# Flamingo block on eight cores: queries projected in two parts with a bank each, and the last value unit moved ahead of the small network

## The chip, the cores and the metric

The kernel runs on all 8 cores of one Trainium2 chip, one batch element per core. The metric is the device time of the slowest core in microseconds, median over runs. Lines are those of the kernel before (L195 is line 195). TensorE is PE in the profile and its weight loads PEld, VectorE is DVE, ScalarE is ACT, GpSimd is POOL, and the queue of SyncE that issues the transfers is SP.

## The reference, cut to what matters

```
x = x + tanh(g_xattn[0]) * attention0(layernorm(x), ctx)      # 16 heads of 32, 100 queries, 722 keys
x = x + tanh(g_ffn[0])   * ternary_ffn(layernorm(x))          # weights rounded to -1, 0, 1; 512 -> 2048 -> 512
x = x + tanh(g_xattn[1]) * attention1(layernorm(x), ctx, ctx) # see below
x = x + tanh(g_ffn[1])   * mixture(layernorm(x))              # 8 experts, 24 rows each, 512 -> 2048 -> 512

attention1: scores = Q K^T / sqrt(32)
    feats  = [mean(scores), mean(max(scores)), mean(var(softmax(scores)))]   # three numbers per head
    log_t  = clip(w3 gelu(w2 gelu(w1 feats + b1) + b2) + b3)                 # the small network
    out    = softmax(Q K^T / (2 exp(log_t))) V                               # then the output projection
```

So the second attention needs a full pass over its scores, only to get three numbers per head. A small network of three matrix products makes a temperature per head out of them, and only then can the weighted sum over the values start.

## The kernel before, in words

The work has two stages, `trunk_stage` (both attentions and the ternary network) and `mixture_stage` (the eight experts). A barrier of all engines stands between them. Each engine's instructions are written out by hand in one function per engine, and each engine runs its own in order, so the order of the work is the order in those functions, with semaphores between engines.

Keys and values of both attentions come from the same context. They are computed in 28 units of 12 products (4 chunks of the contracted width by 3 parts of a split into high and low halves). Key units are 362 columns wide and value units 512. Units of the second attention have no deadline until that attention, so they serve as filling between steps of other work on TensorE (`unit`, L471). Unit `u` after the first keys writes PSUM bank 6 or 7 in turn (`unit_bank`, L348), waits until unit `u - 2` was copied out (`unit_left`, L351), and ScalarE copies a value unit out (`values_out`, L687). `V1 + 5` is the last value unit of the second attention; it covers the last 82 keys.

Queries of a layer: VectorE normalises, TensorE transposes (L184), ScalarE copies (L189), TensorE projects with 16 products into one bank (L195), and VectorE scales, adds the bias and writes `QM` for all 16 heads in one instruction (L201). `QM` has 4 chunks of 4 heads. The scores of a head read one chunk of `QM` and occupy 32 rows of the array, so the heads of a chunk can run side by side.

First attention: scores of two heads, then 11 products of filling, eight times (L551). Head `h` uses the pair of banks `h % 3`, so head 0 has banks 0 and 1, and head 2 has banks 4 and 5. VectorE takes the largest score of every row (L881).

Second attention: scores of head `h` go to the pair of banks `h % 4` (L340, L620). VectorE takes the maxima (L985), ScalarE the exponentials and their sums (L793), and the squares are shared between VectorE (L976) and ScalarE (L787). After head 2, VectorE also sums queries and keys (L991 to L996); after head 4 it scales the small network's weights (L1000). When all heads are done, TensorE transposes the maxima (L633) and starts the last value unit: 4 of its products ahead of the small network's first layer (L636 to L639), 2 after it, 2 after the second layer (L642), 4 after the third (L645). ScalarE applies the two Gelu functions (L800, L802), loads the table of the exponential (L803), takes the exponential (L805) and then copies the last value unit out (L806). VectorE turns that into scaled queries (L1024 to L1031). TensorE then needs those and the value copies (L648) for eight rounds of scores, exponentials and weighing (L649 to L656; `scores` starts with L235).

SP issues the transfers in the order of its own function. The experts' weights are 96 pieces of 1 MB in a ring of 22 places. In the trunk, pieces 13 to 17 wait until all 28 units are computed (L437), piece 18 waits for the place of the second query weights, which is free after the projection (`released`, L359). In the mixture, each further piece waits until the piece in its place is used up (L1083).

## Time and profile before

| | |
|---|---|
| median of 3 runs | 482.2 us (481.84 to 482.31) |
| the profiled execution's own time | 482.32 us |
| span of its slowest core (core 1), first to last instruction | 480.3 us |
| spans of the eight cores | 471.7 to 480.3 us |
| TensorE busy on core 1 | 399.9 us (83%) |
| VectorE busy | 155.3 us (32%) |
| ScalarE busy | 153.6 us (32%) |
| transfers of the experts' weights in the chain that ended last | 34% of the span |

The profiled time lies 2.0 us above the span of the slowest core. The stages on core 1: first attention until about 114 us, the ternary network until 144, the second attention until 220, the mixture from 222 to the end. The busy shares are means over stages with different limits.

### The profile page before, as it was taken

The page shows a single profiled execution, that of the slowest core. Times are in us where ns is not written, and L with a number is a line of the kernel's source. Part 1 is how long each engine was busy: PE and PEld are TensorE (multiplying, and loading weights), DVE is VectorE, ACT ScalarE, POOL GpSimd, SP SyncE. Part 2 cuts the span into 40 slices and gives each one's busy share as a digit, 9 for nine tenths or more (in the row PEclk, how much of TensorE's full clock was granted, in tenths as well). Part 3 has the DMA queues.
Part 4 walks back from the last instruction along what each step waited for, and adds up shares of the span by engine and source line. Part 5 has one row for each costly group of instructions (what it writes and reads, how often), then busy time and mean ns, then how long its engine had stood idle before and what let it go on. Part 6 is the DMA issues. An engine that isn't in the chain of part 4 may idle for free.

```text
span 480.3 us, 7521 instructions; the slowest of 8 cores (471.7 to 480.3 us)
## 1 busy us (share of the span) xinstructions
PE 399.9 (83%) x3189; PEld 238.5 (50%) x3189; DVE 155.3 (32%) x295; ACT 153.6 (32%) x248; POOL 7.6 (2%) x30
## 2 busy tenths in 40 slices
PE   3979998978797878894699999978979789779793
PEld 3975657756376445772355454434324325324440
DVE  2345587756552994123311111101001010010010
ACT  4383464855652684243121221110101101101110
POOL 1000000000001000002000000000000000000000
PEclk9999799999898655788589999966576576675787
DMA  8696254467499601942499999999999999999991
GB/s 207 232 348 230 89 186 167 151 168 251 159 316 338 249 1 41 316 175 93 172 299 320 353 337 343 349 345 338 319 346 342 339 350 348 343 329 334 342 352 70
DMA packets 19452, 124.67 MB, mean 260 GB/s; under 512 B 3084, under 2 KB 3220, under 8 KB 4700
## 3 DMA queue, kind: packets, MB, share of 16 engines
q1 hardware_dynamic: 19420, 124.20, 76.2%
q8 instruction: 25, 0.41, 0.3%
q14 instruction: 7, 0.06, 0.1%
HBM read 123.99 MB, written 0.20 MB: 259 GB/s over the span
## 4 chain that ended last, share of the span: by engine, by line
DMA 34%; PE 16%; DVE 1%; SPq 1%; ACT 1%; issue 1%
DMA ring<-in_moe_gate 27%; PE moe_gu L1144 7%; DMA ring<-in_moe_down 7%; PE moe_fb L1167 5%; PE moe_rb L1144 1%; SPq L1380 1%; PE moe_yb L1144 1%; PE moe_ob L1182 1%; PE moe_gu L1128 1%; PE moe_yb L1116 0%; PE moe_fb L1136 0%; DVE work L1269 0%; PE moe_rb L1111 0%; ACT KT L1221 0%; DVE best L1268 0%
## 5 line engine op out<-in xcount | busy, mean ns | idle before, releaser
L1144 PE MATMUL moe_gu<-ring,xe 128*32 128x512 f32 x512 | 87.5, 768 | 13.8 <-DMA ring<-in_moe_gate 11.2
L1167 PEld LDWEIGHTS moe_fb<-both,KT 128*128 128x128 f32 x512 | 72.7, 226 | 35.4 <-issue 34.1
L1291 DVE COPY KT<-moe_gu 128x512 f32<-128x512 f32 x32 | 22.1, 692 | 199.9 <-PE moe_gu L1144 199.9
L1167 PE MATMUL moe_fb<-both,KT 128*128 128x24 f32 x512 | 76.0, 300 | 0.5 <-ACT KT L1227 0.5
L1227 ACT COPY KT<-moe_gu 128x512 f32<-128x512 f32 x32 | 18.6, 586 | 114.7 <-PE moe_gu L1144 114.7
L489 PE MATMUL trunk_big<-w,ctxT 128*128 128x512 f32 (+1 forms) x144 | 43.0, 447 | 0.0
L1144 PEld LDWEIGHTS moe_gu<-ring,xe 128*32 128x32 f32 x512 | 13.4, 122 | 48.8 <-issue 47.8
L489 PEld LDWEIGHTS trunk_big<-w,ctxT 128*128 128x128 f32 (+1 forms) x144 | 27.6, 201 | 10.9 <-issue 5.0
L1144 PE MATMUL moe_rb<-ring,hT 128*32 128x512 f32 x128 | 21.8, 759 | 8.7 <-DMA ring<-in_moe_down 7.7
L1144 PE MATMUL moe_yb<-ring,hT 128*32 128x512 f32 x128 | 21.8, 758 | 8.0 <-DMA ring<-in_moe_down 8.0
L1233 ACT ACTIVATE sg<-moe_fb 128x96 f32<-128x96 f32 x32 | 8.0, 250 | 58.6 <-PE moe_fb L1167 58.6
L249 ACT ACTIVATE work<-trunk_big 128x1200 f32<-128x1200 f32 x16 | 18.7, 1170 | 24.0 <-PE trunk_big L241 24.0
L699 ACT ACTIVATE tern<-ring,neg_round 128x2048 fp8e4<-128x2048 f32 x12 | 23.9, 1998 | 6.7 <-DVE ring L849 6.7
L513 PE MATMUL trunk_big<-ctxT,w 128*128 128x362 f32 x96 | 18.2, 356 | 8.1 <-ACT ctxT L665 8.1
L627 PE MATMUL trunk_big<-KT,QM 32*100 32x361 f32 x64 | 19.8, 721 | 2.8 <-ACT work L793 2.0
L513 PEld LDWEIGHTS trunk_big<-ctxT,w 128*128 128x128 f32 x96 | 17.9, 211 | 8.1 <-issue 8.1
L486 PE MATMUL trunk_big<-ctxT,w 128*128 128x362 f32 (+1 forms) x96 | 19.2, 340 | 0.0
L881 DVE TENSOR_REDUCE tops<-trunk_big 100x1 f32<-100x722 f32 x16 | 14.1, 905 | 12.0 <-PE trunk_big L536 11.9
L793 ACT ACTIVATE work<-trunk_big,tops 100x722 f32<-100x722 f32 x16 | 13.6, 855 | 12.3 <-DVE tops L985 12.3
L266 PE MATMUL trunk_big<-work,V 128*32 128x100 f32 (+1 forms) x384 | 12.7, 268 | 4.8 <-ACT work L249 4.6
L486 PEld LDWEIGHTS trunk_big<-ctxT,w 128*128 128x128 f32 x96 | 15.5, 188 | 2.0 <-issue 1.1
L274 DVE RECIPROCAL rden<-trunk_big 128x100 f32<-128x100 f32 x8 | 6.3, 782 | 31.5 <-PE trunk_big L266 31.5
(192 smaller groups left out, 408.5 us busy)
## 6 DMA issues: line engine op xcount, KB each, us to landing
ring<-in_moe_gate SPq DMA_DIRECT2D x32, 1024.0 KB, 31.8
ring<-in_moe_up SPq DMA_DIRECT2D x32, 1024.0 KB, 32.4
ring<-in_moe_down SPq DMA_DIRECT2D x32, 1024.0 KB, 32.1
ring<-in_ffn SPq DMA_DIRECT2D x12, 1024.0 KB, 8.5
ring<-in_kv SPq DMA_DIRECT2D x3, 1024.0 KB, 16.9
ring<-in_wq SPq DMA_DIRECT2D x2, 1024.0 KB, 11.7
ring<-in_wo SPq DMA_DIRECT2D x2, 1024.0 KB, 12.5
ring<-in_ctx SPq DMA_DIRECT2D x4, 361.0 KB, 7.2
```

Of the source, the lines that this page charges most:

```text
L249: self.nc.scalar.activation(self.S.ET[:, n % 2].rearrange("p g t q -> p g (t q)"), self.banks[:, :, 0:CHUNKS * NQ], ACT.Exp).then_inc(self ...
L486: last = nc.tensor.matmul(bank[:, 0:cols.stop - cols.start], w[:, sw, i * D + o * P:i * D + (o + 1) * P], ctxT[:, sc, i, cols], start=star ...
L489: last = nc.tensor.matmul(bank[0:SIZES[g], :], ctxT[:, sc, i, g * P:g * P + SIZES[g]], w[:, sw, i * D:(i + 1) * D], start=start, stop=stop)
L513: last = nc.tensor.matmul(unit_bank(u)[:, 0:cols.stop - cols.start], W[0][:, sw, i * D + o * P:i * D + (o + 1) * P], ctxT[:, sc, i, cols], ...
L627: last = nc.tensor.matmul(head_banks(h)[0:NQ, half, 0:KHALF], S.QM[r:r + DH, c, 0, :], KT1[r:r + DH, c, half * KHALF:(half + 1) * KHALF], ...
L699: nc.scalar.activation(tern[:, n, k, :], piece("f", 4 * n + k), ACT.Sign, bias=S.neg_round[:], saturate=False).then_inc(tern_ready, 1)
L793: nc.scalar.activation(S.junk[0:NQ, n % NE_BUF, :].rearrange("p (s k) -> p s k", s=2), head_banks(n)[0:NQ, :, 0:KHALF], ACT.Exp, bias=S.to ...
L881: nc.vector.tensor_reduce(S.tops[0:NQ, h // HPC, h % HPC, 0:1].unsqueeze(2), bank[0:NQ, :, 0:KHALF], axis=AXY, op=ALU.max, negate=True).th ...
L1144: last = nc.tensor.matmul(bank[t * ST:(t + 1) * ST, :], operand(t), w[:, t * BANK:(t + 1) * BANK], start=start, stop=stop)
L1167: last = nc.tensor.matmul(fb[:, p % 2, at:at + CAP], parts[:, 2 * (p % 2) + k, t * P:(t + 1) * P], both[:], start=True, stop=True)
L1227: nc.scalar.copy(parts[:, 2 * (p % 2), :], gu[:, 2 * p % 3, :]).then_inc(gate_out, 1)
L1291: nc.vector.tensor_copy(parts[:, 2 * (p % 2) + 1, :], gu[:, (2 * p + 1) % 3, :]).then_inc(up_out, 1)
```

## The change: what it does

Three edits.

1. The projection of the queries is cut in two parts, for both layers: part 0 is the first chunk of 128 outputs (heads 0 to 3, 4 of the 16 products), part 1 the other three chunks (12 products). Each part has a PSUM bank of its own, its own increment of `q_mm`, and its own copy on VectorE with its own increment of `q_out`. In the first attention both parts run one behind the other (banks 1 and 5), and head 0 waits for part 0's copy only, head 2 for part 1's. In the second attention part 0 runs (bank 5), then the scores of heads 0 to 2, then part 1 (bank 7), and head 3 waits for its copy. VectorE makes the second copy after the work of head 2.
2. In the second attention VectorE's sums of queries and keys move from head 2 to head 5.
3. The last value unit takes bank 0, and waits for the exponentials of 13 heads in place of a copy of an earlier unit. Nine of its products run ahead of the transposes of the maxima, three behind them, and none between the products of the small network. ScalarE copies it out between the two Gelu functions.

The release of the two places of the query weights counts two increments per layer.

```diff
+QUERY_PARTS = range(0, 1), range(1, DC)
...
-    def project(self, pe, layer, bank, wq):
-        pe.wait_ge(self.xnT_ready, layer + 1)
-        for o in range(DC):
+    def project(self, pe, layer, part, bank, wq):
+
+        if part == 0:
+            pe.wait_ge(self.xnT_ready, layer + 1)
+        for o in QUERY_PARTS[part]:
...
-    def queries_out(self, dve, layer, bank):
-        dve.wait_ge(self.q_mm, layer + 1)
...
+    def queries_out(self, dve, layer, part, bank):
+        first, end = QUERY_PARTS[part].start, QUERY_PARTS[part].stop
+        dve.wait_ge(self.q_mm, 2 * layer + part + 1)
...
+        LAST_VALUES = V1 + KC - 1
+
         def unit_bank(u):
-            return big[:, u if u < V0 else 6 + u % 2, :]
+            return big[:, u if u < V0 else 0 if u == LAST_VALUES else 6 + u % 2, :]
...
-                    ("wq", 0): (Q.q_mm, 1), ("wq", 1): (Q.q_mm, 2), ("wo", 0): (T0.y_mm, 1), **{("f", n): (tern_ready, n + 1) for n in range(12)}}
+                    ("wq", 0): (Q.q_mm, 2), ("wq", 1): (Q.q_mm, 4), ("wo", 0): (T0.y_mm, 1), **{("f", n): (tern_ready, n + 1) for n in range(12)}}
...
                     if first == 0:
-                        pe.wait_ge(*unit_left(u - 2))
+                        if u == LAST_VALUES:
+                            pe.wait_ge(first_exp, NH - SETS + 1)
+                        else:
+                            pe.wait_ge(*unit_left(u - 2))
...
-                Q.project(pe, 0, big[:, 1, :], piece("wq", 0))
+                Q.project(pe, 0, 0, big[:, 1, :], piece("wq", 0))
+                pe.wait_ge(*unit_left(5))
+                Q.project(pe, 0, 1, big[:, 5, :], piece("wq", 0))
...
+                    if h == 2:
+                        pe.wait_ge(Q.q_out, 2)
...
-                Q.project(pe, 1, tb[:, 1, :], piece("wq", 1))
-                pe.wait_ge(Q.q_out, 2)
+                Q.project(pe, 1, 0, tb[:, 1, :], piece("wq", 1))
+                pe.wait_ge(Q.q_out, 3)
                 pe.wait_ge(*unit_left(V1 - 1))
                 for h in range(NH):
                     c, r = h // HPC, DH * (h % HPC)
                     if h == 3:
+                        pe.wait_ge(*unit_left(V1 + 3))
+                        Q.project(pe, 1, 1, unit_bank(V1 + 3), piece("wq", 1))
                         pe.wait_ge(*unit_left(V1 + 4))
+                        pe.wait_ge(Q.q_out, 4)
...
+                unit(LAST_VALUES, 0, 9)
                 pe.wait_ge(max1_ready, NH + 1)
                 pe.wait_ge(first_exp, NH)
                 T1.transpose_tops(tops1)
-                unit(V1 + 5, 0, 4)
+                unit(LAST_VALUES, 9)
...
-                unit(V1 + 5, 4, 6)
                 pe.wait_ge(h1_act, 1)
...
-                unit(V1 + 5, 6, 8)
                 pe.wait_ge(h2_act, 1)
...
-                unit(V1 + 5, 8)
                 pe.wait_ge(tops_out, 1)
...
                 nc.scalar.activation(S.hid1[:], mb[0:DM, 0:NH], ACT.Gelu, bias=S.b1_col[:]).then_inc(h1_act, 1)
+                values_out(LAST_VALUES)
                 act.wait_ge(h2_mm, 1)
...
                 nc.scalar.activation(S.inv_t[:].rearrange("p c g -> p (c g)"), S.log_t[:], ACT.Exp, scale=-1.0).then_inc(inv_ready, 1)
-                values_out(V1 + 5)
...
-                Q.queries_out(dve, 0, big[:, 1, :])
+                Q.queries_out(dve, 0, 0, big[:, 1, :])
+                Q.queries_out(dve, 0, 1, big[:, 5, :])
...
-                Q.queries_out(dve, 1, tb[:, 1, :])
-                dve.wait_ge(Q.q_out, 2)
+                Q.queries_out(dve, 1, 0, tb[:, 1, :])
                 for h in range(NH):
+                    if h == 3:
+                        Q.queries_out(dve, 1, 1, unit_bank(V1 + 3))
                     dve.wait_ge(score1_mm, h + 1)
...
-                    if h == 2:
-
+                    if h == 5:
+                        dve.wait_ge(Q.q_out, 4)
                         link(nc.vector.tensor_reduce(S.qsum[:], S.QM[:, :, 0, :], axis=AX, op=ALU.add))
```

## Rows read from the trace of the kernel before

**Rows 1.** The chain that ended last, core 1: start us, us, what.

```profile
439.46 31.98 DMA ring<-in_moe_down
```

**Rows 2.** Page, 40 slices of 12 us: tenths of the transfer engines' time.

```profile
DMA  8696254467499601942499999999999999999991
```

**Rows 3.** SP's queue, core 1, first piece that waits for a used place.

```profile
238.40 0.33 SPq L1380 DMA_DIRECT2D ring<-in_moe_gate  x1
```

**Rows 4.** Span and granted clock of core 6.

```profile
core 6: 471.7 us, clock 0.820
```

**Rows 5.** SP's queue, core 6, the same piece as in rows 3.

```profile
229.73 0.33 SPq L1380 DMA_DIRECT2D ring<-in_moe_gate  x1
```

**Rows 6.** Timeline, core 1, queries of the first attention: start us, us, instruction.

```profile
31.28 3.71 PE L195 MATMUL trunk_big<-xnT,ring 128*128 128x100 f32 x32
35.03 0.57 DVE L201 SCALAR_TENSOR_TENSOR QM<-trunk_big,cols 128x400 f32<-128x400 f32 x1 [4.07 <-PE trunk_big L195]
35.75 1.47 PE L536 MATMUL trunk_big<-KT,QM 32*100 32x361 f32 x8 [0.76 <-DVE QM L201]
```

**Rows 7.** Timeline, core 1, queries and first heads of the second attention.

```profile
148.61 5.42 PE L195 MATMUL trunk_big<-xnT,ring 128*128 128x100 f32 x32 [1.16 <-ACT xnT L189]
154.07 0.57 DVE L201 SCALAR_TENSOR_TENSOR QM<-trunk_big,cols 128x400 f32<-128x400 f32 x1 [7.32 <-PE trunk_big L195]
154.69 1.50 PE L627 MATMUL trunk_big<-KT,QM 32*100 32x361 f32 x16 [0.67 <-DVE QM L201]
156.26 2.54 DVE L985 TENSOR_REDUCE tops<-trunk_big 100x1 f32<-100x722 f32 x3 [1.62 <-PE trunk_big L627]
...
159.54 0.57 DVE L991 TENSOR_REDUCE qsum<-QM 128x4 f32<-128x400 f32 x1
...
160.75 0.91 DVE L985 TENSOR_REDUCE tops<-trunk_big 100x1 f32<-100x722 f32 x1
```

**Rows 8.** Windows, core 1: us, busy of PE, PEld, DVE, ACT, POOL, PEclk, DMA, GB/s.

```profile
149.00:150.00 1.00, 1.00 (x8) 1.00 (x7) 0.00 (x0) 0.00 (x0) 0.00 (x0) 0.57 0.93 336
...
152.00:153.00 1.00, 1.00 (x9) 1.00 (x9) 0.00 (x0) 0.00 (x0) 0.00 (x0) 0.72 1.14 336
...
160.70:170.00 9.30, 9.22 (x25) 4.77 (x23) 9.27 (x20) 6.73 (x16) 0.00 (x0) 0.50 0.36 148
...
196.00:197.00 1.00, 1.00 (x24) 0.83 (x20) 0.00 (x0) 0.00 (x0) 0.00 (x0) 0.54 0.94 295
```

**Rows 9.** Timeline, core 1, end of the heads and the small network.

```profile
171.53 5.07 PE L627 MATMUL trunk_big<-KT,QM 32*100 32x361 f32 x13
...
179.84 0.90 PE L216 MATMUL trunk_big<-ident,tops 100*128 100x100 f32 x4 [3.25 <-ACT work L793]
...
180.44 2.01 PE L489 MATMUL trunk_big<-w,ctxT 128*82 128x512 f32 x4
...
182.83 0.38 PE L639 MATMUL trunk_big<-varr,w_scaled 100*64 100x16 f32 x2
...
184.21 0.61 PE L642 MATMUL trunk_big<-hid,w2T 64*128 64x16 f32 x2
...
184.85 0.27 ACT L802 ACTIVATE hid<-trunk_big,b_col 64x16 f32<-64x16 f32 x1 [1.34 <-PE trunk_big L642]
185.14 1.28 ACT L662 ACT_TABLE_LOAD   x1
...
186.94 0.22 ACT L805 ACTIVATE inv_t<-log_t 128x16 f32<-128x16 f32 x1 [0.31 <-DVE log_t L1021]
...
188.26 0.32 DVE L223 SCALAR_TENSOR_TENSOR top_parts<-top_high,lower,QMs 128x100 fp32r<-128x100 f32 x1
...
189.07 0.62 PE L235 MATMUL trunk_big<-top_parts,ones_r 32*128 32x300 f32 x4 [0.72 <-ACT V L690]
```

**Rows 10.** Timeline, core 1, first instruction of rounds 2 and 3 of the second attention.

```profile
196.17 0.62 PE L235 MATMUL trunk_big<-top_parts,ones_r 32*128 32x300 f32 x4
...
198.95 0.41 PE L235 MATMUL trunk_big<-top_parts,ones_r 32*128 32x300 f32 x4 [0.22 <-ACT work L249]
```

More of the change, by code:

```diff
@@ L197, in project @@
         last.then_inc(self.q_mm, 1)
-    def queries_out(self, dve, layer, bank):
-        dve.wait_ge(self.q_mm, layer + 1)
-        self.nc.vector.scalar_tensor_tensor(out=self.S.QM[:, :, 0, :], in0=bank[:, 0:DC * NQ].rearrange("p (c q) -> p c q", c=DC), scalar=SCALE,
-                                            in1=self.S.cols[:, layer, 0, :].unsqueeze(2).broadcast_to([P, DC, NQ]), op0=ALU.mult, op1=ALU.add).then_inc(self.q_out, 1)
+    def queries_out(self, dve, layer, part, bank):
+        first, end = QUERY_PARTS[part].start, QUERY_PARTS[part].stop
+        dve.wait_ge(self.q_mm, 2 * layer + part + 1)
+        self.nc.vector.scalar_tensor_tensor(out=self.S.QM[:, first:end, 0, :], in0=bank[:, first * NQ:end * NQ].rearrange("p (c q) -> p c q", q=NQ), scalar=SCALE,
+                                            in1=self.S.cols[:, layer, 0, first:end].unsqueeze(2).broadcast_to([P, end - first, NQ]),
+                                            op0=ALU.mult, op1=ALU.add).then_inc(self.q_out, 1)
 class Turned:
```

## The prediction, as it was made before the result was seen

> **What bounds the kernel now.** I read the chain of waits first. It ends in the mixture, and its last long piece is a wait for an expert's weights [rows 1]. The slices of the page say why: from the 21st slice on the transfer engines are full to the end [rows 2]. That stretch has a fixed length. In the queue of SP the first piece that waits for a used place is issued at 238.40, and the span of core 1 is 480.3 us, 241.9 later [rows 3]; on core 6 the same piece goes out at 229.73 and the span is 471.7 us, 242.0 later [rows 4, 5]. So the core that starts this stream late ends late by as much, and a microsecond saved ahead of the stream is one at the end. Ahead of it stand the trunk and the mixture's routing, which the change does not touch. The slices before the 21st are mostly not full of transfers, so there the engines' own chains count, and I read them in the timeline around the three edits.
>
> **Part A, queries of the first attention.** Now the 32 records of the projection end at 34.99, VectorE's copy lasts until 35.60, and TensorE starts the first scores at 35.75 after 0.76 of idleness [rows 6]. Part 0 is a quarter of the records, so it ends 0.93 after 31.28, at 32.2, and its copy (estimate 0.30 from the 0.57 for four times the width) is done by 32.6, while TensorE runs part 1 until 34.99. Heads 0 and 1 start right behind it, at about 35.05: 0.70 earlier. The second copy (0.30 to 0.57; I take 0.50, nearest to the wide one) lies beside those scores and is needed for head 2 only, after 11 products of filling. What part 1 waits for, the copy of key unit 5 on VectorE, is done before the projection starts, since the copy of the queries stands behind it in VectorE's order and waited 4.07 [rows 6]. From there to the stream each wait is for another engine, or for a transfer that a finished step had released, so the shift should travel on. Bounds 0 and 0.76; I take **0.7**.
>
> **Part B, queries of the second attention.** Before: projection 148.61 to 154.03, copy, scores of four heads from 154.69, first maximum at 156.26, that is 1.57 after the scores' start [rows 7]. From there VectorE has no pause: three maxima end at 158.80, a square, then the sums from 159.54 until the fourth maximum at 160.75, and it stays busy 9.27 of the next 9.30 us [rows 7, 8]. So the stage is VectorE's, and what counts is when the fourth maximum starts and what is left to do then.
>
> After: part 0 takes a quarter of 5.42, 1.36, until 149.97; its copy 0.30; scores of heads 0 to 2 start at 150.35. The granted clock fell to its lower level (1.2 GHz) in the second 149 to 150, 0.57 on average, and came back to 2.4 GHz in the second 152 to 153 [rows 8]. So I let these scores run at the lower level: the maximum starts up to twice 1.57 later, at about 153.1. Three maxima (2.54) and the square (0.8) end at 156.5. Part 1 starts at about 152.6; at the higher clock it takes 24/32 of 3.71 [rows 6], 2.8, and is done at 155.4, hidden under VectorE. The second copy (0.50) ends at 157.0, the scores of heads 3 to 6 start, and the fourth maximum at 158.6. Queued behind the waiting copy on VectorE are all later maxima, so this wait, some 1.6 of idleness, is paid in full. Before it was 160.75, so 2.1 are won, but the sums (160.75 less 159.54, 1.2) are now still to come after head 5. That leaves **0.9**.
>
> Bounds: with the higher clock throughout, the first maximum starts at 151.9, the square ends at 155.2, the fourth maximum starts at 157.3, and 2.2 are won. With the lower one from part 1 on, part 1 lasts 5.6 and the scores behind it up to 3.1: the fourth maximum starts at 161.9, and 2.3 are lost. I take 0.9, as the projection now also began at the lower clock and got the higher one back while it ran.
>
> **Part C, the last unit and the small network.** Four things happen.
>
> First, nine products run ahead of the transposes. TensorE is done with the scores at 176.60, and the transposes start at 179.84, after 3.25 of waiting [rows 9]. Nine products at 0.43 to 0.50 (four take 2.01, the last one's drain included) fill 3.9 to 4.5 us, so the transposes come 0.7 to 1.3 later. Behind them three products in place of four give back 0.45. The first layer ends 0.2 to 0.8 later; the lower end is nearer, as a drain is paid once. I take 0.2.
>
> Second, the products between the layers go. Now the first layer ends at 183.21 (182.83 and 0.38) and the exponential starts at 186.94, 3.73 later [rows 9]. Without them the chain is Gelu 0.27, second layer 0.61, Gelu 0.27, with about 0.04 for each hand-over: 1.25. What is late next is not the third layer but ScalarE's table: 1.28 for the load [rows 9] and 0.2 (estimate) for the small activation behind it, so the exponential starts at 2.79. That wins 0.94.
>
> The Trainium skill puts a table change higher: "ScalarE: Activation LUTs", section "What ACT_TABLE_LOAD costs", counts a drain of about 1.38 us beside a load of 1.28, some 2.66 in all. By that, an estimate, the exponential would start at 3.9, later than now, and the whole sum would be 1.7. The trace disagrees: the second Gelu ends at 185.12 and the exponential starts 1.82 later [rows 9].
>
> Third, the last copy of values no longer stands at the end. The scaled queries are ready at 188.58, but the first round starts at 189.07, released by that copy [rows 9]. It now lies beside the second layer. That wins 0.45.
>
> Fourth, SP sees the last unit done some 6 us sooner and issues its five pieces then; no step of the trunk reads them, so this costs and wins nothing.
>
> Sum of C: 0.94 and 0.45 less 0.2, **1.2**; bounds 0.6 and 1.8.
>
> **The sum.** 0.7 + 0.9 + 1.2 = 2.8 us. Against the profiled execution, 482.32 us, that makes 479.5. The median of the runs shown is 482.2, so the same sum from there differs by 0.1.
>
> **The rivals.**
> *B turns into a loss.* TensorE stays at 1.2 GHz through part 1, now that a copy and three heads break the projection up, and VectorE starves in front of head 3. For it speaks that the clock fell right there; against it, that it came back within the projection. B is then -2.3 and the total 0.4 slower: 482.7, no measurable change. Chance 0.17.
>
> *The rounds stay at the low clock: slower.* Rounds 1 and 2 of the second attention took 189.07 to 196.17, 3.55 each; the clock came back around 196.9 (0.54 in that second, at 196 to 197), and the next round took 2.78 [rows 8 to 10]. With TensorE idle between the layers, the return could fail. Six rounds at 3.55 instead of 2.78 are 4.6, so 479.5 becomes 484.1; it decides as soon as four or more further rounds stay low. Against it: the clock was low from before 160.70 on [rows 8], products between the layers or not, and came back only when the rounds themselves ran. Chance 0.10.
>
> The Trainium skill, "TensorE: Matmul & The Clock Gate", section "HAM oscillation — how this bites in real kernels", speaks for this rival: pauses of TensorE bring its clock down, and each burst then starts slow. By that rule the rounds start slow, which the trace shows already; that they stay slow it does not show.
>
> *The dense block lifts the clock.* Twelve products with only the transposes between them might bring 2.4 GHz back ahead of the rounds; two rounds at 2.78 win 1.5 more: 478.0. Chance 0.13.
>
> *A goes lost.* The first shift is eaten at a wait I took for movable, or the copies' banks hold each other up: 480.2. Chance 0.05.
>
> **How the numbers follow.** The forecast keeps 0.55. A measurement of this kernel can tell about 0.2%, 1.0 us. Forecast, lifted clock and lost A are faster by more, 0.73 together, less 0.03 for the forecast's own low end: 0.70. The loss in B gives no change, with what the forecast leaves: 0.18. Slow rounds, and a deeper loss in B, are slower: 0.12. The range goes from the lifted clock with C at its upper bound (477.4) to the loss in B (482.7); the slow rounds lie outside.
>
> **What would show it.** Right: first scores at about 0.06 behind the first projection; part 1 of the second ending under VectorE's first maxima; the fourth maximum about 2 us sooner after the projection's start than 12.1; 2.8 from the first layer's end to the exponential; the first round released by VectorE and not by a copy; the stream still 242 long. Wrong: VectorE idle more than 3 us ahead of head 3, a granted clock of 0.5 beyond the third round, or a first scores' gain that has gone by the ternary network.

## The result, and the profile after

The changed kernel takes 480.69 us in the median of 20 runs, the kernel before 482.56 in 20 runs on the same chip. The ratio is 0.9949, with a 95% interval of 0.9928 to 0.997: 2.5 us less, between 1.4 and 3.5. The ratio is over the fast runs alone, as in some executions of either kernel the cores of one die show a lower clock and the time is longer. The profiled execution of the changed kernel took 478.46 us. Lines in this part are those of the changed kernel: the projection is L198, its copy L205, the second attention's scores L644, the maxima L1002, the first instruction of a round L240.

The cores' spans and clocks (two of eight), and the slices of the transfer engines:

```profile
core 2: 474.7 us, clock 0.804
...
core 5: 476.4 us, clock 0.810
```

```profile
DMA  7995451556499609506399999999999999999990
```

The transfers are full from the 21st slice on, as in [rows 2], and the core that starts the stream late still ends late. On core 5, the slowest, SP's queue shows the first piece that waits for a used place at 233.53, 242.9 before the end of the span:

```profile
233.53 0.33 SPq L1397 DMA_DIRECT2D ring<-in_moe_gate  x1
```

**Part A.** Timeline of core 5, queries of the first attention (start us, us, instruction), against [rows 6]:

```profile
30.15 3.71 PE L198 MATMUL trunk_big<-xnT,ring 128*128 128x100 f32 x32
31.21 0.26 DVE L205 SCALAR_TENSOR_TENSOR QM<-trunk_big,cols 128x100 f32<-128x100 f32 x1 [1.39 <-PE trunk_big L198]
...
33.79 1.47 PE L550 MATMUL trunk_big<-KT,QM 32*100 32x361 f32 x8
...
33.90 0.47 DVE L205 SCALAR_TENSOR_TENSOR QM<-trunk_big,cols 128x300 f32<-128x300 f32 x1 [2.42 <-PE trunk_big L198]
```

The first copy ends at 31.47 under part 1, and the scores start 3.64 after the projection's start, where [rows 6] show 4.47. The row of the scores has no idle time any more. The second copy starts while they run.

**Part B, on a core that keeps its clock.** Timeline of core 5, second attention, against [rows 7]:

```profile
145.58 1.11 PE L198 MATMUL trunk_big<-xnT,ring 128*128 128x100 f32 x8 [1.16 <-ACT xnT L190]
...
147.04 1.49 PE L644 MATMUL trunk_big<-KT,QM 32*100 32x361 f32 x12 [0.35 <-DVE QM L205]
148.46 2.92 PE L198 MATMUL trunk_big<-xnT,ring 128*128 128x100 f32 x24
148.53 2.54 DVE L1002 TENSOR_REDUCE tops<-trunk_big 100x1 f32<-100x722 f32 x3 [1.54 <-PE trunk_big L644]
...
151.82 0.47 DVE L205 SCALAR_TENSOR_TENSOR QM<-trunk_big,cols 128x300 f32<-128x300 f32 x1
...
153.89 0.91 DVE L1002 TENSOR_REDUCE tops<-trunk_big 100x1 f32<-100x722 f32 x1 [1.61 <-PE trunk_big L644]
...
158.48 0.55 DVE L1008 TENSOR_REDUCE qsum<-QM 128x4 f32<-128x400 f32 x1
```

Part 1 ends at 151.38, before VectorE is ready for its copy, and the fourth maximum starts 8.31 after the projection's start; in [rows 7] it was 12.14.

**Part B, on a core that loses it.** The same stretch on core 2, and two windows of it (busy of PE, PEld, DVE, ACT and POOL, then the granted clock):

```profile
140.61 1.29 PE L198 MATMUL trunk_big<-xnT,ring 128*128 128x100 f32 x8 [1.16 <-ACT xnT L190]
...
142.26 2.75 PE L644 MATMUL trunk_big<-KT,QM 32*100 32x361 f32 x12 [0.35 <-DVE QM L205]
144.94 5.44 PE L198 MATMUL trunk_big<-xnT,ring 128*128 128x100 f32 x24
145.02 2.54 DVE L1002 TENSOR_REDUCE tops<-trunk_big 100x1 f32<-100x722 f32 x3 [2.81 <-PE trunk_big L644]
...
150.42 0.47 DVE L205 SCALAR_TENSOR_TENSOR QM<-trunk_big,cols 128x300 f32<-128x300 f32 x1 [2.04 <-PE trunk_big L198]
...
153.77 0.91 DVE L1002 TENSOR_REDUCE tops<-trunk_big 100x1 f32<-100x722 f32 x1 [2.88 <-PE trunk_big L644]
...
173.53 0.18 DVE L1021 COPY tops<-tops 100x16 f32<-100x16 f32 x1
```

```profile
141.00:142.00 1.00, 0.90 (x7) 0.65 (x5) 0.06 (x1) 0.00 (x0) 0.00 (x0) 0.70 1.27 352
142.00:143.00 1.00, 0.74 (x5) 0.46 (x8) 0.20 (x1) 0.00 (x0) 0.00 (x0) 0.50 0.93 270
```

The clock falls to 1.2 GHz within part 0. The scores (2.75 for 1.49) and part 1 (5.44 for 2.92) then take nearly twice as long, and VectorE, which [rows 7] show busy nearly without a pause from the first maximum on, stands idle 2.04 ahead of the copy and 2.88 ahead of head 3. The fourth maximum starts 13.16 after the projection's start, 1.0 later than in [rows 7], with the sums still to come. The last line is the copy of all the maxima, 32.92 after the projection's start.

I took the same two starts from the timeline of every core: that of the second projection, and that of VectorE's copy of all the maxima behind the last head (L1021). Five cores of the changed kernel have 28.1 us between them, cores 2, 3 and 6 have 32.3 to 32.9. In the kernel before, six have 30.7 and two 29.1. So part B has two outcomes in one execution.

**Part C.** Timeline of core 5, end of the heads and the small network, against [rows 9], and four windows of it:

```profile
170.87 4.13 PE L499 MATMUL trunk_big<-w,ctxT 128*82 128x512 f32 x9
...
173.66 0.18 DVE L1021 COPY tops<-tops 100x16 f32<-100x16 f32 x1
...
174.80 0.87 PE L221 MATMUL trunk_big<-ident,tops 100*128 100x100 f32 x4
...
175.37 1.11 PE L499 MATMUL trunk_big<-w,ctxT 128*82 128x512 f32 x3
...
176.67 0.27 PE L657 MATMUL trunk_big<-varr,w_scaled 100*64 100x16 f32 x2
...
177.29 0.39 PE L659 MATMUL trunk_big<-hid,w2T 64*128 64x16 f32 x2 [0.36 <-ACT hid L815]
...
177.72 0.27 ACT L818 ACTIVATE hid<-trunk_big,b_col 64x16 f32<-64x16 f32 x1
178.01 1.28 ACT L677 ACT_TABLE_LOAD   x1
...
179.41 0.20 ACT L821 ACTIVATE inv_t<-log_t 128x16 f32<-128x16 f32 x1
...
181.17 0.62 PE L240 MATMUL trunk_big<-top_parts,ones_r 32*128 32x300 f32 x4 [2.74 <-DVE top_parts L228]
```

```profile
174.00:175.00 1.00, 1.00 (x5) 0.63 (x4) 0.92 (x2) 0.98 (x2) 0.00 (x0) 0.50 0.00 0
175.00:176.00 1.00, 1.00 (x7) 0.87 (x6) 0.80 (x5) 0.55 (x2) 0.00 (x0) 0.60 0.00 0
178.00:179.00 1.00, 0.39 (x2) 0.29 (x2) 0.41 (x2) 0.99 (x1) 0.00 (x0) 1.00 0.41 66
179.00:180.00 1.00, 0.00 (x0) 0.00 (x0) 0.32 (x2) 0.60 (x3) 0.00 (x0) 0.60 0.80 319
```

The exponential starts 2.47 after the first layer's end (3.73 in [rows 9]), the table load is the late one, and VectorE releases the first round. The windows show what [rows 8, 9] did not have: during the dense block the clock comes back to 2.4 GHz, and it falls again when TensorE has nothing more to do. On all eight cores it was back around the network, and low again when the rounds began.

### The profile page after: what moved, and what is told of

The parts are those of the page before. It is cut to its first block, busy times and chain, and to the rows that moved or that the text cites. A ratio compares the mean times of both kernels' runs of the same rounds, so it can differ in the third digit from the quotient of the medians.

```text
span 476.4 us, 7523 instructions; the slowest of 8 cores (467.9 to 476.4 us)
## 1 busy us (share of the span) xinstructions
PE 396.6 (83%) x3189; PEld 239.7 (50%) x3189; DVE 155.9 (33%) x297; ACT 153.8 (32%) x248; POOL 7.6 (2%) x30
## 4 chain that ended last, share of the span: by engine, by line
DMA 28%; PE 22%; DVE 1%; SPq 1%; ACT 1%; issue 1%
DMA ring<-in_moe_gate 21%; PE moe_gu L1161 8%; PE moe_fb L1184 7%; DMA ring<-in_moe_down 7%; PE moe_rb L1161 2%; PE moe_yb L1161 2%; SPq L1397 1%; PE moe_ob L1199 1%; PE moe_gu L1145 1%; PE moe_fb L1153 0%; PE moe_yb L1133 0%; DVE work L1286 0%; PE moe_rb L1128 0%; ACT KT L1238 0%; DVE best L1285 0%
## 5 line engine op out<-in xcount | busy, mean ns | idle before, releaser
L1161 PE MATMUL moe_gu<-ring,xe 128*32 128x512 f32 x512 | 85.6, 750 | 16.9 <-DMA ring<-in_moe_gate 15.3
L1184 PEld LDWEIGHTS moe_fb<-both,KT 128*128 128x128 f32 x512 | 74.5, 231 | 35.6 <-issue 34.3
L1184 PE MATMUL moe_fb<-both,KT 128*128 128x24 f32 x512 | 77.8, 304 | 0.2 <-ACT KT L1244 0.2
L499 PE MATMUL trunk_big<-w,ctxT 128*128 128x512 f32 (+1 forms) x144 | 41.8, 440 | 0.0
L1161 PE MATMUL moe_rb<-ring,hT 128*32 128x512 f32 x128 | 23.8, 841 | 8.0 <-DMA ring<-in_moe_down 7.1
L644 PE MATMUL trunk_big<-KT,QM 32*100 32x361 f32 x64 | 18.0, 678 | 3.4 <-ACT work L808 1.9
## 6 DMA issues: line engine op xcount, KB each, us to landing
ring<-in_moe_up SPq DMA_DIRECT2D x32, 1024.0 KB, 32.9
ring<-in_moe_down SPq DMA_DIRECT2D x32, 1024.0 KB, 32.5
```

The source lines that it names most:

```text
L499: last = nc.tensor.matmul(bank[0:SIZES[g], :], ctxT[:, sc, i, g * P:g * P + SIZES[g]], w[:, sw, i * D:(i + 1) * D], start=start, stop=stop)
L644: last = nc.tensor.matmul(head_banks(h)[0:NQ, half, 0:KHALF], S.QM[r:r + DH, c, 0, :], KT1[r:r + DH, c, half * KHALF:(half + 1) * KHALF], ...
L1161: last = nc.tensor.matmul(bank[t * ST:(t + 1) * ST, :], operand(t), w[:, t * BANK:(t + 1) * BANK], start=start, stop=stop)
L1184: last = nc.tensor.matmul(fb[:, p % 2, at:at + CAP], parts[:, 2 * (p % 2) + k, t * P:(t + 1) * P], both[:], start=True, stop=True)
```

## The experiments

All ratios are to the kernel before, run on the same chip. Lengths of stretches are differences of starts or ends of rows, taken on each core. "Projection to maxima" is the stretch named above, "maxima to layer" goes from there to the end of the first layer, "layer to exponential" and "exponential to round" are the next two.

| kernel | ratio, 95% | projection to maxima, cores | maxima to layer, layer to exponential, exponential to round (means) |
|---|---|---|---|
| before | 1 | 30.7 on six, 29.1 on two | 3.90, 3.74, 2.13 |
| changed | 0.9949, 0.9928 to 0.997 | 28.1 on five, 32.3 to 32.9 on three | 3.22, 2.48, 1.76 |
| A alone | 0.9988, 0.9961 to 1.0014 | 29.1 to 30.7 on seven, 32.2 on one | as before |
| B alone | 1.0023, 0.9996 to 1.005 | 28.1 on one, 32.3 to 33.1 on seven | as before |
| C alone | 0.9944, 0.9913 to 0.9975 | 29.1 to 30.7 on seven, 32.3 on one | 2.76, 2.48, 1.76 |
| A and C | 0.9916, 0.989 to 0.9942 | 29.1 on four, 30.7 on two, 32.3 on two | 2.91, 2.48, 1.76 |
| clock kept | 0.9848, 0.9793 to 0.9902 | 28.1 on all | 3.16, 2.48, 1.76 |
| kept and filled | 0.9871, 0.9827 to 0.9916 | 27.9 on all | 2.80, 2.68, 1.94 |
| filled ahead, timed | 0.9833, 0.976 to 0.9906 | 28.0 on all | 3.00, 2.48, 1.76 |

**A alone.** The first attention's queries as in the changed kernel; the second's in one part, the last unit as before.

```diff
-QUERY_PARTS = range(0, 1), range(1, DC)
+QUERY_PARTS = ((range(0, 1), range(1, DC)), (range(0, DC),))
...
-                unit(LAST_VALUES, 0, 9)
```

> Part A alone: the queries of the first attention in two parts, the rest as in the kernel before. Theory (each part adds up on its own): first scores 3.64 us after the start of the first projection instead of 4.47, first maximum 5.2 instead of 6.0, nothing else moved, time 0.8 us shorter (ratio 0.998). Rival (the shift is eaten at a wait on the way to the second attention, or by other dips of the clock): the same 0.8 at the scores, but a time ratio of 1.000.

Projection to first scores is 3.64 on all eight cores (4.47 before). From the first scores to the second projection the mean over the cores is 109.35 (109.64 before), but the cores lie between 106 and 111 there, so one kernel settles little. Over the seven kernels with part A and nothing added ahead of the second projection (56 cores) the mean is 109.3, over the three without part A (24 cores) 109.6. A gain that got lost would make this stretch 0.83 longer, and it is no longer at all: the 0.83 is carried through the ternary network. The time alone can't tell 0.83 us from nothing.

**B alone.** The second attention in two parts as in the changed kernel; the first attention and the last unit as before.

```diff
-QUERY_PARTS = range(0, 1), range(1, DC)
+QUERY_PARTS = ((range(0, DC),), (range(0, 1), range(1, DC)))
```

> Part B alone: the queries of the second attention in two parts with the scores of three heads between them, the sums moved to head 5. Theory (two kinds of cores): from the start of the second projection to the copy of the maxima 28.1 us on cores whose clock stays at 2.4 GHz through the projection, against 30.7 or 29.05 in the kernel before, and 32 to 33 on cores where it falls to 1.2 GHz there; as the slowest core decides, the time ratio is between 0.997 and 1.004. Rival (the forecast's 0.9 us on each core): about 29.8 on all cores and a ratio of 0.998.

Seven of eight cores have the long outcome here, one the short one, and no core lies between. The core with the short one has a span of 467.0 us, the others 476.3 to 480.8. The ratio of 1.0023 is on the side of a loss, though its interval still holds 1. This kernel moves the sums too, which was not tried by itself; the idle time of the long outcome stands ahead of head 3, and the sums now stand behind head 5.

**C alone.** Both projections in one part, the last unit as in the changed kernel.

```diff
-QUERY_PARTS = range(0, 1), range(1, DC)
+QUERY_PARTS = ((range(0, DC),), (range(0, DC),))
```

> Part C alone: the last value unit ahead of the small network, nothing between its products. Theory (the dense block brings the clock back just as the network starts): copy of the maxima to the end of the first layer 3.2 us instead of 3.9, from there to the exponential 2.5 instead of 3.7, to the first round 1.8 instead of 2.1, together 2.3 us; ratio 0.995. Rival (the forecast's sizes at the low clock, 1.2 us): 4.1, 2.8 and 1.7, ratio 0.9975.

From the copy of the maxima to the first round it takes 7.0 us in place of 9.77, and the ratio of 0.9944 is 2.7 us: C alone brings what the whole change does.

**A and C.** The changed kernel with the second projection in one part.

```diff
                 Q.project(pe, 1, 0, tb[:, 1, :], piece("wq", 1))
...
-                        Q.project(pe, 1, 1, unit_bank(V1 + 3), piece("wq", 1))
```

> Parts A and C without B. Theory (B wins on some cores what it loses on others, and the slowest core decides): 3.1 us shorter than the kernel before, ratio 0.9935, no slower than the changed kernel (0.995) and with less spread between cores. Rival (B is a gain at the end, the three add up): ratio 0.9965, slower than the changed kernel.

0.9916 is 4.0 us less than before, 1.6 us better than the changed kernel. The two intervals overlap (0.989 to 0.9942 and 0.9928 to 0.997), so the times alone don't show that B loses; the rows of the cores, with the kernels below, show how it can. Here 32.3 appears without part B: on these two cores the clock had fallen by the projection's start.

**Parts back to back.** A and C, and part 1 of the second projection directly behind part 0.

```diff
                 Q.project(pe, 1, 0, tb[:, 1, :], piece("wq", 1))
+                pe.wait_ge(*unit_left(V1 + 3))
+                Q.project(pe, 1, 1, unit_bank(V1 + 3), piece("wq", 1))
...
-                    if h == 3:
-                        Q.queries_out(dve, 1, 1, unit_bank(V1 + 3))
+                Q.queries_out(dve, 1, 1, unit_bank(V1 + 3))
```

> Parts A and C as in the changed kernel; the second attention's queries in two parts with a bank each, but part 1 directly behind part 0, with no scores between, and both copies ahead of the first maximum. Theory (what makes part B lose is that part 1 stands between scores in a stretch where TensorE may be at 1.2 GHz; ahead of the scores it costs nothing): first scores about 0.6 us earlier after the projection's start than in the kernel with A and C alone, 5.4 to 5.5 where that had 6.08 and 3.8 to 3.9 where it had 4.45, and from the first maximum on the same 23.0 on every core; projection to copy of the maxima 30.1 and 28.5 where it was 30.7 and 29.07. Rival (splitting the projection itself delays its end or keeps the clock down on more cores): projection to first scores 6.0 or more on most cores, or the first maximum no earlier than 7.6 behind the projection's start.

Timeline of its core 0, where the projection ran partly at the low clock:

```profile
140.72 5.42 PE L198 MATMUL trunk_big<-xnT,ring 128*128 128x100 f32 x32 [1.16 <-ACT xnT L190]
...
146.07 2.15 PE L644 MATMUL trunk_big<-KT,QM 32*100 32x361 f32 x16
```

5.35 from projection to first scores (6.08 before) on five cores, 3.7 on two (4.45), 6.9 on one, and 1.49 from there to the first maximum on all. Projection to maxima is 0.8 shorter in each mode: 29.9, 28.3 and, on the one core, 31.5. So cutting the projection is sound at either clock; what loses is three heads between its parts at 1.2 GHz. Of this kernel there are rows and no interval.

**Clock kept.** The changed kernel with products that nobody reads, in TensorE's waits around the second projection.

```diff
+                def busy(count, at):
+                    for _ in range(count):
+                        nc.tensor.matmul(big[:, at, :], ctxT[:, 0, 0, 0:P], W[1][:, 0, 0:D], start=True, stop=True)
+                busy(3, 3)
                 Q.transpose(pe, 1, tb[:, 0, :])
                 unit(V1 + 4, 10)
+                busy(5, 3)
                 pe.wait_ge(*arrived("wq", 1))
                 Q.project(pe, 1, 0, tb[:, 1, :], piece("wq", 1))
+                busy(1, 3)
...
                         Q.project(pe, 1, 1, unit_bank(V1 + 3), piece("wq", 1))
+                        busy(4, 6)
```

> The changed kernel, and products that nobody reads in TensorE's waits around the second projection: 3 ahead of the transposes of the normalised rows, 5 ahead of part 0, 1 behind part 0, 4 behind part 1. Theory (the two modes of part B are the clock at which its part 0, three heads and part 1 run): with TensorE busy through the waits it stays at 2.4 GHz, and all eight cores show 28.1 from the projection's start to the copy of the maxima and 1.50 from first scores to first maximum, where the changed kernel has 32.3 to 32.9 on three cores; against the kernel with A and C alone 2.6 less on its slower cores, so a ratio to the kernel before of about 0.986 to 0.989. Rival (the modes come from the order itself, from the copy of values or from transfers, and the clock only goes with them): two or more cores still at 32 and a ratio of 0.992 or above.

Timeline of its core 3, start of the projection and copy of the maxima:

```profile
145.06 1.11 PE L198 MATMUL trunk_big<-xnT,ring 128*128 128x100 f32 x8
...
173.13 0.18 DVE L1030 COPY tops<-tops 100x16 f32<-100x16 f32 x1
```

All eight cores have 28.1 here and 1.49 from first scores to first maximum, and the ratio is 0.9848. Products that compute nothing made the kernel about 1% faster than the changed one, so the two outcomes are the clock's.

**Filled ahead only, and filled inside only.** The same with the 3 and 5 products ahead of part 0 alone (first diff), or the 1 and 4 behind part 0 and part 1 alone (second).

```diff
+                busy(3, 3)
                 Q.transpose(pe, 1, tb[:, 0, :])
                 unit(V1 + 4, 10)
+                busy(5, 3)
```

```diff
                 Q.project(pe, 1, 0, tb[:, 1, :], piece("wq", 1))
+                busy(1, 3)
...
                         Q.project(pe, 1, 1, unit_bank(V1 + 3), piece("wq", 1))
+                        busy(4, 6)
```

> The changed kernel with products that nobody reads only ahead of part 0 of the second projection: 3 ahead of the transposes and 5 behind the unit's last products; none behind part 0 and part 1. Theory (the three slow cores lost the clock in the waits ahead of the projection, not in those inside it): all cores at 2.4 GHz at part 0, first scores to first maximum 1.50 and projection to copy of the maxima 28.1 on all or all but one. Rival (the wait for part 0's copy, or that for part 1's bank, is what lets it fall): two or more cores with 32 or more and a first maximum 2.7 behind the first scores.

> The changed kernel with products that nobody reads only behind part 0 (1) and behind part 1 (4) of the second projection, none ahead of it. Theory (the clock is lost ahead of the projection): the two modes stay, two to seven cores with a projection that starts at 1.2 GHz, first scores to first maximum 2.7 and 32 or more to the copy of the maxima, and 28.1 on the rest. Rival (the clock is lost in the waits that the change made inside the projection): 28.1 on all or all but one.

Filled ahead: 28.1 on all eight cores, in one execution of 471.68 us. Filled inside: 28.1 on three cores, 32.5 to 32.6 on five, in one execution of 478.06 us. Windows around the projection, first core 2 of the kernel filled ahead (its projection starts at 142.00), then core 4 of the one filled inside (141.03):

```profile
140.00:141.00 1.00, 1.00 (x8) 0.86 (x7) 0.11 (x1) 0.57 (x3) 0.74 (x1) 1.00 0.99 328
141.00:142.00 1.00, 0.99 (x6) 0.51 (x4) 0.00 (x0) 0.85 (x2) 0.55 (x1) 1.00 1.04 344
142.00:143.00 1.00, 1.00 (x8) 0.93 (x8) 0.00 (x0) 0.00 (x0) 0.00 (x0) 1.00 0.98 311
```

```profile
140.00:141.00 1.00, 0.00 (x0) 0.00 (x0) 0.00 (x0) 0.89 (x2) 0.57 (x1) 1.00 1.14 352
141.00:142.00 1.00, 0.96 (x5) 1.00 (x5) 0.00 (x0) 0.00 (x0) 0.00 (x0) 0.51 0.86 279
```

In the second fence TensorE waits through the whole microsecond ahead of the projection, and the projection then gets the low clock. So the outcome is settled ahead of part 0, in waits that the change neither made nor touched.

**Block behind.** A and C without B, and of C only that nothing stands between the layers: four products of the last unit ahead of the network as before, eight behind it, the copy at its old place.

```diff
-                unit(LAST_VALUES, 0, 9)
...
-                unit(LAST_VALUES, 9)
+                unit(LAST_VALUES, 0, 4)
...
+                unit(LAST_VALUES, 4)
                 pe.wait_ge(tops_out, 1)
```

> Parts A and C without B, but of C only that no product stands between the layers: four products stand ahead of the network as in the kernel before, the other eight behind the third layer, ahead of the rounds, and the last copy of values at its old place behind the exponential. Theory (C wins by two things: nine products ahead of the transposes bring 2.4 GHz back for the network, and the rounds find the unit done): copy of the maxima to the end of the first layer 3.9 as before, first layer to exponential 2.8 at the low clock (2.5 in the changed kernel, 3.74 before), exponential to first round 3.5 to 4.5 since eight products and the copy now end last, where the changed kernel has 1.76; together 10.2 to 11.2 where before had 9.77 and the changed kernel 7.4. Rival (the gain is only the products taken from between the layers, wherever they go): 3.9, 2.8 and 2.1, together 8.8.

3.89, 2.69 and 3.55, together 10.1, in one execution: close to the theory's numbers, and far from the rival's 8.8. Emptying the gaps between the layers is worth 1.05 at the low clock, but all of that and more is lost when the eight products and the copy end last. The rest of C's gain is that the block stands ahead.

**Filled layers.** A and C without B, with one product that nobody reads ahead of the second layer, one ahead of the third, six ahead of the rounds.

```diff
+                def fill(count, at):
+                    for _ in range(count):
+                        nc.tensor.matmul(big[:, at, 0:D // 2], S.ones[:], S.VT1[:, 0, 0:D // 2], start=True, stop=True)
...
+                fill(1, 7)
                 pe.wait_ge(h1_act, 1)
...
+                fill(1, 7)
                 pe.wait_ge(h2_act, 1)
...
+                fill(6, 7)
                 pe.wait_ge(tops_out, 1)
```

> Parts A and C without B, and products that nobody reads between the layers of the small network (one ahead of the second, one ahead of the third) and six ahead of the first round, each of ones by 256 columns of values. Theory (the clock that the nine products brought back falls again in the waits of the network, and so the first two rounds start at 1.2 GHz): TensorE stays at 2.4 GHz into the rounds, whose first two take 2.8 each in place of 3.55, so first round to the mixture's first transposes is about 1.5 less than the 35 to 36 of the other kernels; first layer to first round is longer by 0.3 at most. Rival (the rounds' own pauses set the clock): the first two rounds stay at 3.55.

Timeline of its core 0, first instructions of rounds 0, 1 and 2, then the same of its core 1:

```profile
181.58 0.41 PE L240 MATMUL trunk_big<-top_parts,ones_r 32*128 32x300 f32 x4
...
184.03 0.41 PE L240 MATMUL trunk_big<-top_parts,ones_r 32*128 32x300 f32 x4 [1.39 <-ACT work L254]
...
187.13 0.62 PE L240 MATMUL trunk_big<-top_parts,ones_r 32*128 32x300 f32 x4
```

```profile
177.99 0.41 PE L240 MATMUL trunk_big<-top_parts,ones_r 32*128 32x300 f32 x4
...
180.45 0.41 PE L240 MATMUL trunk_big<-top_parts,ones_r 32*128 32x300 f32 x4 [1.39 <-ACT work L254]
...
182.83 0.41 PE L240 MATMUL trunk_big<-top_parts,ones_r 32*128 32x300 f32 x4 [0.21 <-ACT work L254]
```

In [rows 9, 10] the first two rounds took 7.1 us together (189.07 to 196.17). On core 1, and on five more, they take 4.8 here, 2.3 less; on cores 0 and 5 they take 5.5, as the clock fell again within the second round (1.00 in 184 to 185 and 0.50 in 185 to 186 on core 0). Layer to round is 0.4 longer, not 0.3. From the first round to the mixture the mean over the cores is 33.7 us, against 34.8 with A and C alone and 36.0 before; the cores scatter by 3 us. So less arrives at the mixture than the first two rounds win. Of this kernel too there are rows and no interval.

**Kept and filled, and filled ahead with a timing.** The first joins all that paid (3, 4, 1 and 4 products around the projection, 1, 1 and 6 around the network). The second keeps only the 3 and 4 ahead of part 0. Both also copy the transposed rows ahead of the fifth value unit, which was not tried by itself:

```diff
-                values_out(V1 + 4)
                 Q.transposed_out(act, 1, tb[:, 0, :])
+                values_out(V1 + 4)
```

> The changed kernel with all that paid so far: products that nobody reads around the second projection (3 ahead of the transposes, 4 ahead of part 0, 1 behind it, 4 behind part 1) and between the layers and ahead of the rounds (1, 1 and 6), and the copy of the transposed rows for the second projection ahead of that of the fifth value unit on ScalarE. Theory (all of these are the clock, and a microsecond ahead of the stream is one at the end): 28.1 from projection to copy of the maxima on all cores, 7.2 to 7.4 from there to the first round, 33 to 34 from the first round to the mixture, the second projection some 0.5 sooner; about 1 to 2 less than the changed kernel with the clock kept, so a ratio to the kernel before of 0.980 to 0.987. Rival (the gains take each other's place, since a clock kept up early falls back later): ratio 0.987 or above, with rounds of 3.5 coming back on several cores.

> The changed kernel with products that nobody reads only ahead of part 0 of the second projection (3 ahead of the transposes, 4 ahead of part 0), and the copy of the transposed rows ahead of that of the fifth value unit on ScalarE. Theory (the clock that the first 2 us of the projection find decides, and one microsecond ahead of the stream is one at the end): 28.0 from projection to copy of the maxima on all cores, and a ratio to the kernel before of 0.983 to 0.989, below the 0.995 of the changed kernel. Rival (part B's win is given back behind it, in the rounds or the stream): 28.0 and yet a ratio of 0.992 or above.

Both have 27.9 to 28.0 on all cores, and both beat the changed kernel (0.9871 and 0.9833). Between them and the kernel with the clock kept (0.9848) the intervals tell no difference. For kept and filled the ratio lies at the edge of its theory's range and of its rival's. The rival's slow first rounds did not come (2.45 on all cores), but its giving back did: the first two rounds take 4.8 or 5.5 in place of 7.1, and yet the mean from the first round to the mixture is 34.1, where the three kernels with products around the projection and none in the network have 34.3 to 34.7. Seven products in two places ahead of the projection are the smallest of these edits.

## Why the prediction came out as it did

The sum of 2.8 us is near the measured 2.5, but two of its three terms were off, in opposite directions, so that this nearness is luck. The sum also took the stream's length as fixed, from two cores; over the eight of the kernel before it is 240.2 to 243.4, a scatter as large as the gain.

**Part A was right in its mechanism and a little small**: 0.83 for 0.70. The scores start 3.64 after the projection, not 3.77. The gain travels on, and the rival in which it is lost is out.

**Part B is the step that failed.** It was put at +0.9 because "the projection now also began at the lower clock and got the higher one back while it ran". It is one or the other, by core: where TensorE holds 2.4 GHz through it, the win is 2.6 against the cores with 30.7 before (1.0 against those with 29.1); where it loses it, the loss against 30.7 is 1.6 to 2.2. These are close to the two bounds, +2.2 and -2.3. No core showed the middle that I forecast. VectorE then stands idle 2.04 and 2.88 ahead of head 3 on core 2, together more than the 3 us that were named as a sign of being wrong.

What the step missed is that the return of the clock hangs on the projection running on. In the kernel before, six cores lose the clock soon after the projection's start and have it back while it runs, at the latest 4.2 us after its start; with the parts back to back, five cores do the same, by 4.3. With three heads between the parts, two of the three low cores had it back only as part 1 ended, 10.2 and 10.3 us after the start (its last products end at 151.16 on core 6 and 152.90 on core 3, where the microseconds from 150 and from 152 were granted 0.53 and 0.58), the third not at all in this stretch. Where the clock has fallen by the projection's start, projection to maxima is 32.2 to 32.3 with the projection in one part too (five cores in four kernels without part B), and there part B loses nothing.

Two bounds that are two levels of one clock are not a range to choose a value in. Each core has its own level, and the kernel's time is that of the slowest of eight. That is how B can win on five cores and still not pay: the comparison of A and C with the whole puts it at -1.6 us and B alone at -1.1, neither clear of noise by itself. In the mean over cores, projection to maxima is 30.8 in the two kernels with part B and no added products (16 cores), and 30.4 in the six with the projection in one part (48 cores). In the profiled execution the slowest core was one with the short outcome, late for other reasons (111.8 from the first scores to the second projection and 38.2 from the first round to the mixture, where the means are 109.3 and 36.0); that one execution doesn't show the cost.

Of the rival in which B turns into a loss, the mechanism is what the low cores show, and B alone came out on its side, if not clear of noise. It did not decide the total, because C gave more.

**Part C was under-sized**: 1.2 forecast, 2.3 measured in the changed kernel (9.77 to 7.46) and 2.8 alone. Term by term: nothing between the layers, 0.94 forecast, 1.05 at the low clock and 1.26 with the higher one; the copy that no longer ends last, 0.45 forecast, 0.37 measured. The third term had the wrong sign. The transposes do come later (1.14 behind the copy of the maxima on core 5, 0.6 of it new), but I let the first layer run at the low clock and end 0.2 later. It ended 0.7 sooner, and 1.1 sooner with C alone, since the block brings the clock back. This is half of the rival in which the dense block lifts the clock. Its other half, faster rounds, did not happen: 3.24 and 3.85 on core 5 for the first two, 7.1 as before, as the clock had fallen again by 180. With the waits filled, the two rounds do run in 4.8 on six cores and 5.5 on two. So the rival's condition was missing in the changed kernel, and its price of 1.5 was too small where the clock is kept (2.3).

For the table, the exponential starts 1.42 after the end of the second Gelu. The Trainium skill, "ScalarE: Activation LUTs", section "What ACT_TABLE_LOAD costs", counts a drain beside the load and some 2.66 in all; the rows here have the load at 1.28 and the next activation 0.01 behind it, so they disagree with it again.

The slow rounds came on two cores, and not for the four further rounds that would have decided. Every core before was granted 0.78 to 0.98 in its third round. Cores 0 and 5 of the changed kernel were granted 0.50 in it, and core 5 still 0.51 in the fourth, which is the prediction's sign of a low clock beyond the third round. On both, TensorE pauses in the third round. Timeline of core 5, from the second round's start to the fourth's:

```profile
184.41 0.62 PE L240 MATMUL trunk_big<-top_parts,ones_r 32*128 32x300 f32 x4 [1.38 <-ACT work L254]
...
188.26 0.62 PE L240 MATMUL trunk_big<-top_parts,ones_r 32*128 32x300 f32 x4
...
192.19 1.61 PE L246 MATMUL trunk_big<-QMs,KT 32*128 32x100 f32 x22 [2.94 <-issue]
...
195.89 0.62 PE L240 MATMUL trunk_big<-top_parts,ones_r 32*128 32x300 f32 x4
```

In the mean over the cores, first round to mixture is 36.0 as before. The stream was 242.2 to 245.1 long on the cores of the profiled execution, 1.8 more in the mean than before. In the four kernels that hold the whole change and products ahead of the projection the means are 240.3 to 241.8, which speaks for the execution and not the change as its cause.

## What to carry to other kernels

When a stage's price depends on the granted clock, write it as two outcomes with a share of cores each, and remember that the slowest core decides: an edit that wins on most cores can lose. Before cutting a dense run of products into pieces with other engines' steps between, look at what TensorE does just ahead of it, and fill that wait if the clock can fall there. Where a block of independent products is to be placed, try it ahead of a chain of small dependent products: here the stretch took 7.0 to 7.5 with the block ahead, 9.8 with the block between the products and 10.1 with most of it behind them.

## What the hardware showed that I had not expected

Cores with the same work and the same waits ahead of the projection (0.74 and 1.16 us on core 5, which kept its clock, 0.75 and 1.16 on core 2, which lost it) differ in the clock they get. The Trainium skill, "TensorE: Matmul & The Clock Gate", section "HAM oscillation — how this bites in real kernels", says that a wait between bursts takes the clock down and the next burst starts slow. The trace agrees on core 4 of the kernel filled inside, where TensorE did nothing from 140 to 141 and was granted 0.51 in the next microsecond, and it disagrees on the five cores of the changed kernel that had the same waits and kept 2.4 GHz. On which cores the clock falls differs from kernel to kernel: three, seven and five of eight in the changed kernel, B alone and filled inside.

In the rounds TensorE pauses once or twice on every core of the kernel before and of the changed one, for up to 3.0 us, with no releaser in the profile. A pause stands at the same instruction on most cores of a kernel (over 1 us in the fourth round, behind 6 of 24 products of the row sums, on seven cores of either kernel) and elsewhere in the kernel with filled layers, which has more instructions ahead. It goes in part with the scatter between cores from the first round to the mixture: in the changed kernel the cores whose longest pause is 1.51 have 34.3 to 35.3, the one with 3.04 has 36.7, and those with 2.94, or with 2.40 and 1.18, whose pauses start a round earlier, have 38.2 and 37.8. Its cause was not tried.
